# A graph network with an fp8 feed-forward part on one core: the last maximum, the last product and the order of steps 0 to 3

### What is the reference?

```python
def hypergraph_conv(x, adj, W, b):
    H = (adj != 0); w = adj[:, 0, :]                 # 512 x 512 mask, edge weights
    Dn, Be = 1 / (H @ w), 1 / H.sum(axis=1)          # 0 where the sum is 0
    m = Be * (H.T @ (x @ W.T))
    return Dn * (H @ m) + b
def gnn(x):                                          # x normalised by rows
    h = layer_norm(relu(hypergraph_conv(x, adj, W1, b1)), gamma, beta)
    return hypergraph_conv(h, adj, W2, b2) + x
def ffn(v, weight):                                  # v normalised by rows
    s = 448 / max(|v|)                               # over all graphs and rows
    q, wq = fp8(v * s), fp8(weight.T * w_scale)
    return (q @ wq.T) / (s * w_scale)
x = x + gnn(layernorm(x)); out = x + ffn(layernorm(x))
```

### Which lines change?

Behind the last graph, the mean of each row tile is taken as soon as the tile is there; ScalarE takes the mean off into a tile of its own, VectorE reduces its absolute values and multiplies the maxima by the inverse deviation. The absolute values of the feed-forward part are taken without the scale, which the rounding term then applies. The last product runs in two halves of the sum, its result is added by VectorE in two halves of the rows, and one store follows; the subtraction of the last graph's second half comes behind the output of graph 13. Twelve transposes without a use follow the product of graph 13. The number of graphs accumulated in memory stays nine. In steps 0 to 3 some work of GpSimd and VectorE changes its place, and the inverse degrees stay in PSUM.

```diff
 # GpSimd
             def v_inverse_std(g):
-                pool.wait_ge(v_moments, g + 1)
+                pool.wait_ge(v_moments, g + 1 if g < G - 1 else G - 1 + TILES)
...
             nc.gpsimd.tensor_tensor(w2g, w2_raw, gamma_row..., ALU.mult)
+            x_inverse_std(1)
             pool.wait_ge(beta_in, 16)
             nc.gpsimd.tensor_tensor(w2b, w2_raw, beta_row..., ALU.mult)
             def step(n):
-                if n == 0:
-                    x_inverse_std(1)
...
-                if n > 1 and live(n + 1):
+                if n > 2 and live(n + 1):
                     u_low(n + 1)
                 if 0 < n < G:
                     xw_low(n - 1, 0)
                     xw_low(n - 1, 1)
                 if 0 < n < G:
                     r_low(n, 0)
-                if n < 2:
+                if n < 3:
                     u_low(n + 1)
 # ScalarE
+            def centre_last(t):
+                act.wait_ge(v_moments, G + t)
+                nc.scalar.activation(last_neg_mean[:, t:t + 1], v_mv[:, t, 0:1], ACT.Copy, scale=-1.0)
+                act.wait_ge(last_neg_mean_done, t + 1)
+                nc.scalar.activation(centred[:, t, :], x1[:, G - 1, t, :], ACT.Identity, bias=last_neg_mean[:, t:t + 1])
...
+                if n == G + 1:
+                    for t in range(TILES):
+                        centre_last(t)
-            act.wait_ge(ffn_scales_done, 1)
             def ffn_abs(n):
-                nc.scalar.activation(q_abs[n % 2], vT_banks[n % 2]..., ACT.Abs, scale=ffn_scale[:, 8:9])
+                nc.scalar.activation(q_abs[n % 2], vT_banks[n % 2]..., ACT.Abs)
...
                 if live(n):
                     ffn_abs(n)
+                if n == 1:
+                    for t in range(TILES):
+                        normalise_v(G - 1, t)
 # VectorE
             def degrees(n):
-                now = dinv_first[:, :] if n == 0 else dinv
-                nc.vector.scalar_tensor_tensor(now, deg, 0.0, deg_inv[:, :], ALU.is_gt, ALU.mult)
+                nc.vector.scalar_tensor_tensor(dinv, deg, 0.0, deg_inv[:, :], ALU.is_gt, ALU.mult)
-                if n > 0:
-                    nc.vector.tensor_scalar(dinv2[n % 2][:, :], now, dinv_mul[:, 1:2], None, ALU.mult)
-                nc.vector.tensor_scalar(dinv1[:, :], now, dinv_mul[:, 0:1], None, ALU.mult)
+                if n == 0:
+                    nc.vector.tensor_scalar(dinv_first[:, :], dinv, 1.0, None, ALU.mult)
+                else:
+                    nc.vector.tensor_scalar(dinv2[n % 2][:, :], dinv, dinv_mul[:, 1:2], None, ALU.mult)
+                nc.vector.tensor_scalar(dinv1[:, :], dinv, dinv_mul[:, 0:1], None, ALU.mult)
-            def largest_v_from_x1(g):      # maximum and minimum of x1, then scale, shift, |.|
+            def last_mean(t):
+                nc.vector.bn_aggr(v_mv[:, t, :], v_six[:, t, :])
+            def largest_centred(t):
+                nc.vector.tensor_reduce(largest[:, t:t + 1], centred[:, t, :], AX.X, ALU.max, apply_absolute_value=True)
+            def largest_last_v():
+                link(nc.vector.tensor_tensor(largest[:, :], largest[:, :], v_rstd[:, :], ALU.mult))
+                nc.vector.tensor_reduce(v_amax[:, G - 1:G], largest[:, :], AX.X, ALU.max)
-            def apply_scale_of_w2():
+            def bias_of_xw():
                 link(nc.vector.tensor_scalar(bias_mul[:, :], w_inv[:, 1:2], X_SCALE, None, ALU.mult))
-                link(nc.vector.tensor_scalar(dinv_mul[:, 1:2], w_pow2[:, 1:2], 1.0 / X_SCALE, None, ALU.mult))
-                nc.vector.tensor_scalar(dinv2[0][:, :], dinv_first[:, :], dinv_mul[:, 1:2], None, ALU.mult)
                 nc.vector.tensor_scalar(beta_w2[:, :], bias_bank, bias_mul[:, :], None, ALU.mult)
                     if n == 1:
+                        bias_of_xw()
                         finish_w2()
-                        apply_scale_of_w2()
+                        link(nc.vector.tensor_scalar(dinv_mul[:, 1:2], w_pow2[:, 1:2], 1.0 / X_SCALE, None, ALU.mult))
                     degrees(n)
...
                 if n == 1:
                     ffn_magnitude()
+                    nc.vector.tensor_scalar(dinv2[0][:, :], dinv_first[:, :], dinv_mul[:, 1:2], None, ALU.mult)
...
                     for t in range(TILES):
                         add_o(n, t)
+                        if n == G and t > 0:
+                            last_mean(t - 1)
+                        if n == G and t > 1:
+                            largest_centred(t - 2)
                         if n == G:
                             v_stats(n - 1, t)
-            v_aggregate(G - 1)
-            largest_v_from_x1(G - 1)
+            last_mean(TILES - 1)
+            largest_centred(TILES - 2)
+            largest_centred(TILES - 1)
+            largest_last_v()
...
-                nc.vector.tensor_scalar(q_rounder[n % 2], q_abs[n % 2], ROUND_FLOOR * ROUND_UP, None, ALU.max)
+                nc.vector.tensor_scalar(q_rounder[n % 2], q_abs[n % 2], ffn_scale[:, 8:9], ROUND_FLOOR * ROUND_UP, ALU.mult, ALU.max)
+            def last_out(q):
+                dve.wait_ge(last_y_psum, q + 1)
+                row = x1[:, G - 1, 2 * q:2 * q + 2, :]
+                nc.vector.scalar_tensor_tensor(row, last_y[:, 2 * q:2 * q + 2, :], ffn_scale[:, 7:8], row, ALU.mult, ALU.add)
                 ffn_sum(n)
-                if n < ADDED + 2 or n == G - 1:
+                if n < ADDED + 2:
                     ffn_subtract(n)
...
+            ffn_subtract(G - 1)
             ffn_plain_out(G - 2)
-            ffn_plain_out(G - 1)
+            last_out(0)
+            last_out(1)
 # TensorE
+            def last_product():
+                pe.wait_ge(q_low_done, G)
+                pe.wait_ge(q_sum_done, G)
+                for k in range(DT):
+                    if k == 1:
+                        pe.wait_ge(q_last_done, 1)
+                    for t in range(TILES):
+                        nc.tensor.matmul(last_y[:, t, :], qT[(G - 1) % 2][:, k, PART * t:PART * (t + 1)], wq[:, k, :], ...)
...
-                if live(n - 1):
+                if 0 < n < G:
                     product(n - 1)
+                if n == G - 2:
+                    pe.wait_ge(q_sum_done, G - 1)
+                    for _ in range(12):
+                        nc.tensor.transpose(bank[4][:, 0:PART], ident[:, :], ident[:, :])
+            last_product()
```

More of the change, by code:

```diff
@@ L123, in adjacency_gnn_then_fp8_ffn @@
         v_var, v_rstd, v_neg_mean, v_shift = small(TILES), small(TILES), small(TILES), small(TILES)
-        v_amax, extremes = small(G), small(2, TILES)
+        v_amax, largest, last_neg_mean = small(G), small(TILES), small(TILES)
         w_amax, w_amax_all, w_safe, w_pow2, w_inv, w_mul = small(4), small(4), small(4), small(4), small(4), small(4)
@@ L192, in adjacency_gnn_then_fp8_ffn @@
         vT_banks = [psum[:, 4 + 2 * p:6 + 2 * p, :] for p in range(2)]
-        y_banks = [psum[:, 2 * (g % 2):2 * (g % 2) + 2, :] for g in range(G - 1)] + [vT_banks[(G - 2) % 2]]
+        y_banks = [psum[:, 2 * (g % 2):2 * (g % 2) + 2, :] for g in range(G - 1)]
+        last_y = psum[:, 4:8, 0:D]
+        centred = h[:, 2:4, :].rearrange("p a f -> p (a f)").rearrange("p (k d) -> p k d", k=TILES)
         ffn_amax_bank = bank[0]
@@ L234, in adjacency_gnn_then_fp8_ffn @@
             sem("v_six_done"), sem("v_moments"), sem("v_var_done"), sem("v_rstd_done"), sem("v_shift_done"), sem("v_done"), sem("v_amax_done"))
-        extremes_done = sem("extremes_done")
+        largest_done = sem("largest_done")
         row_amax_done, row_amax_T, ffn_scales_done = sem("row_amax_done"), sem("row_amax_T"), sem("ffn_scales_done")
@@ L238, in adjacency_gnn_then_fp8_ffn @@
             sem("vT_psum"), sem("q_abs_done"), sem("q_rounder_done"), sem("q_sum_done"), sem("q_low_done"), sem("q_high_done"))
-        q_last_done = sem("q_last_done")
+        q_last_done, last_y_psum = sem("q_last_done"), sem("last_y_psum")
+        last_neg_mean_done, centred_done = sem("last_neg_mean_done"), sem("centred_done")
         y_psum, y_done, x1_stored, out_added, out_done, out_stored = (
@@ L330, in _ @@
             for g in range(ADDED, G):
-                sp.wait_ge(out_done, g - ADDED + 1)
+                sp.wait_ge(out_done, g - ADDED + 1 + (g == G - 1))
                 sp.dma_start(out_dram[g], x1[:, g, :, :]).then_inc(out_stored, 16)
@@ L478, in _ @@
                     wait(pool, y_psum, n - 1)
-                    pool.wait_ge(q_rounder_done, min(n + 2, G))
+                    if n < G - 1:
+                        pool.wait_ge(q_rounder_done, n + 2)
                     nc.gpsimd.tensor_tensor(qT[n % 2][:, 0, :], q_sum[n % 2][:, 0:C], q_rounder[n % 2][:, 0:C], ALU.subtract).then_inc(q_low_done, 1)
@@ L538, in normalise_v @@
                                      bias=v_shift[:, t:t + 1], scale=v_rstd[:, t:t + 1]).then_inc(v_done, 1)
+            def centre_last(t):
+                act.wait_ge(v_moments, G + t)
```

(57 more changed lines are left out.)

### What did one profiled run look like?

The page is one execution under the profiler, slowest core; times in us unless marked ns, Lnnn a source line. Parts: engine busy times, 40 slices in busy tenths (PEclk is TensorE's granted clock), DMA queues, the critical chain, the costliest instruction groups (busy, mean ns, idle before and its releaser), DMA issues.

```text
span 477.5 us, 9994 instructions
## 1 busy us (share of the span) xinstructions
PE 441.5 (92%) x3484; PEld 327.0 (68%) x3484; DVE 370.5 (78%) x1046; ACT 336.6 (70%) x724; POOL 359.8 (75%) x406
## 2 busy tenths in 40 slices
PE   3888999999999999999999999999999999948873
PEld 2455866777777777777777686868686776737652
DVE  5889887878787868686868687778777666688996
ACT  2686859696878787868687778787877758436850
POOL 4966698979797878888797979797979765114894
PEclk9999999999999999999999999999999999987998
DMA  7865729393948575685657484648353333100997
GB/s 265 277 154 142 193 45 239 71 256 54 235 76 234 77 213 98 185 126 157 152 134 177 124 183 107 145 95 170 73 137 53 81 35 63 26 1 0 189 231 288
DMA packets 112851, 66.37 MB, mean 139 GB/s; under 512 B 103952, under 2 KB 104848, under 8 KB 110752
## 3 DMA queue, kind: packets, MB, share of 16 engines
q1 hardware_dynamic: 111472, 60.97, 53.6%
q0 software_dynamic: 1296, 4.72, 5.2%
q10 hardware_dynamic: 32, 0.03, 0.0%
HBM read 27.43 MB, written 13.11 MB: 85 GB/s over the span
## 4 chain that ended last, share of the span: by engine, by line
PE 72%; DVE 11%; POOL 9%; issue 5%; ACT 1%; DMA 1%; SPq 0%; POOLq 0%; DVEq 0%; ACTq 0%
PE banks L1135 10%; PE banks L1206 5%; PE banks L1224 5%; PE banks L1262 5%; PE banks L1208 5%; PE banks L1207 5%; PE banks L1263 5%; PE banks L1225 5%; PE banks L1189 5%; PE banks L1215 5%; PE banks L1214 5%; PE banks L1216 5%; PE banks L1190 5%; DVE r_parts L1096 3%; DVE H L1092 1%
## 5 line engine op out<-in xcount | busy, mean ns | idle before, releaser
L418 POOL TENSOR_TENSOR r_parts<-h,r_parts 128x512 f16<-128x512 f32 x64 | 74.0, 1158 | 51.7 <-ACT r_parts L552 51.6
L1206 PE MATMUL banks<-w_hi,rT_hi 128*128 128x256 f16 x256 | 69.8, 273 | 2.5 <-DVE beta_w L941 1.3
L1207 PE MATMUL banks<-w_lo,rT_hi 128*128 128x256 f16 x256 | 69.8, 273 | 0.0
L1208 PE MATMUL banks<-w_hi,rT_lo 128*128 128x256 f16 x256 | 69.8, 273 | 0.0
L857 DVE SCALAR_TENSOR_TENSOR h<-banks,rows,b_all 128x512 f32<-128x512 f32 x64 | 47.6, 749 | 27.9 <-PE banks L1216 27.9
L1135 PE MATMUL banks<-u_hi,H 128*128 128x257 f16 x256 | 56.2, 277 | 1.9 <-POOL u_lo L366 1.9
L1135 PE MATMUL banks<-u_lo,H 128*128 128x256 f16 x256 | 55.4, 273 | 0.0
L524 ACT ACTIVATE m_hi<-banks,rows 128x256 f16<-128x256 f32 x64 | 30.0, 473 | 35.0 <-DVE rows L798 35.0
L1224 PE MATMUL banks<-rT_lo,H 128*128 128x256 f16 x240 | 53.3, 273 | 1.2 <-POOL rT_lo L414 1.2
L537 ACT ACTIVATE v<-x,rows 128x256 f32<-128x256 f32 x64 | 34.5, 590 | 27.0 <-POOL rows L410 27.0
L1225 PE MATMUL banks<-rT_lo,H 128*128 128x256 f16 x240 | 53.3, 272 | 0.0
(11 more groups left out here) (192 smaller groups left out, 1213.3 us busy)
## 6 DMA issues: line engine op xcount, KB each, us to landing
v<-in_adj_dram SPq DMA_DIRECT2D x16, 1024.0 KB, 6.3
x<-in_x_dram SPq DMA_DIRECT2D x16, 512.0 KB, 7.1
out_dram<-x SPq DMA_DIRECT2D x16, 512.0 KB, 7.8
out_dram<-x POOLq DMA_DIRECT2D x9, 512.0 KB, 7.1
v<-in_L_gnn_W_dram SPq DMA_DIRECT2D x2, 512.0 KB, 5.4
rT_hi<-r_parts SPq DMA_TRANSPOSE x64, 3.9
rT_lo<-r_parts SPq DMA_TRANSPOSE x64, 2.5
b_all<-in_L_gnn_b_dram SPq DMA_DIRECT2D x1, 256.0 KB, 7.4
```

Of the source, the lines that this page charges most:

```text
L418: nc.gpsimd.tensor_tensor(r_lo[:, t, :], h[:, t, :], r_hi[:, t, :], ALU.subtract).then_inc(r_lo_done, 1)
L1206: nc.tensor.matmul(dst, rT_hi[:, t, k, :], w2_hi[:, k, :], start=(k == 0), stop=False)
L1207: nc.tensor.matmul(dst, rT_hi[:, t, k, :], w2_lo[:, k, :], start=False, stop=False)
L1208: ins = nc.tensor.matmul(dst, rT_lo[:, t, k, :], w2_hi[:, k, :], start=False, stop=(k == FT - 1))
```

### What were the times without the change?

| what | us |
|---|---|
| median of 3 runs (lowest, highest) | 479.36 (478.63, 479.74) |
| the profiled execution's own time | 479.34 |
| its span | 477.5 |
| PE busy | 441.5 (92%) |
| DVE busy | 370.5 (78%) |
| POOL busy | 359.8 (75%) |
| ACT busy | 336.6 (70%) |

### Did it help?

The edit hardly moved the run time (-0.26%).

The changed kernel took 477.56 us (median of 20 runs, 475.89 to 479.02), the kernel before 478.62 us in as many runs (477.86 to 479.74). The ratio is 0.9974, 95% interval 0.9966 to 0.9982: faster by 1.06 us, where 2.8 us was forecast. The profiled execution took 477.56 us, its span is 475.8 us.

The account below looks back on a forecast made before the run. TensorE was taken to set the time through the sixteen graph steps, VectorE's chain and pace afterwards. Gains of 1.2 + 0.8 + 0.4 + 0.4 = 2.8 us took 479.4 to 476.5 us, range 474.6 to 478.2.

Parts of the forecast that it names:

- The bias of step 1: Step 1: TensorE's 1.3 us wait for beta_w2 goes because VectorE makes it first; counted as 1.2 us gained.
- other waits: Early steps: other waits of TensorE may take over from the two removed, so only 1.2 and 0.8 us were counted.
- The low part of xw in step 2: Step 2: TensorE's 1.2 us wait for xw_lo shrinks because GpSimd's u_low of about 2 us comes later; 0.8 us gained.
- The earlier inverse deviation: Early steps: x_inverse_std(1) moved earlier on GpSimd counts nothing, because another GpSimd product then lies beside make_u.
- The maximum and the scale: Behind the last edge sums: reductions and abs leave the chain, means and scale products join it; net gain 0.4 us.
- the 1.4 us of means and reductions between the additions: Behind the last edge sums: means and two reductions between additions delay the last moment by about 1.4 us.
- The rounding term: Feed-forward part: no cost counted in the sum; 0.44 us for 1024 bf16 elements was the known time.
- the way to a slower end: The rounder loses its speed with a second scalar: 1.1 us sixteen times, ending near 487 us; slower had chance 0.07.
- The end: Last output, 1.28 us, is split and an output replaces the subtraction: about 0.4 us gained, slightly more at full clock.

### Why the gain was smaller than predicted

The main cause of the measured 1.06 us (ratio 0.9974) is the order of VectorE's work in step 1: the bias of the second convolution is now made ahead of the low part of W2 and of a small product that took 1.11 us, so TensorE no longer stands 1.3 us for it. With the new order of steps 0 to 3 alone the kernel took 478.13 us beside 478.71 us. The bias was not moved alone; it is what is left of that order. The two moves on GpSimd (the low part of a later graph's input later, the inverse deviation of the next one's earlier) cost nothing when each was put back (ratios to before of 0.9965 and 0.9973, with 0.9974 for the whole change), and the inverse degrees in PSUM shorten a product of step 0 behind which VectorE stood 1.27 us for GpSimd in the kernel before. The new part behind the last graph, alone, took 478.69 beside 478.89 us, which its interval (0.9985 to 1.0004) doesn't tell from nothing: it wins about 1.0 us ahead of the first rounding term and 0.7 us at the last outputs, and pays 0.8 to 0.9 us for a slower rounding term and, in some executions, up to 0.9 us at the last store. How often the last store is slow can't be told from one trace of each kernel, so what this part is worth on average stays open.

- *Direction and range.* Faster was forecast, and 477.56 us lies in 474.6 to 478.2. The gain was 2.8 us in the forecast and 1.06 us on the chip. The forecast started from 479.36 us, the median of three runs; 20 runs give 478.62 us. That the time lies in the range is owed to its width of 3.6 us: of the forecast's terms one was worth nothing, one was too large, and a cost was left out.
- *The bias of step 1, forecast 1.2 us.* The mechanism was right, the term too large. Counted from GpSimd's first product with gamma to the first addition of step 1, the traces show 37.78 us before and 36.99 after, 0.8 us less; in four kernels with parts of the change undone, but this one kept, it was 36.71 to 37.16 us. What took the rest is the DMA transposes of r. They leave one queue one behind the other, about 1.3 us each, and in four of the six traces with the new order one of them held the queue for 1.96 to 2.40 us and TensorE waited 0.4 to 0.9 us for them. In the other two traces TensorE shows no such wait, and 0.92 and 1.07 us were won. What makes a transpose slow, the runs don't show. With the new order alone the lead was lost altogether in the traced execution (37.93 us): there TensorE waited the 0.9 us, and GpSimd had also stood 0.47 us for VectorE behind the gamma product, because step 0 was late. The forecast allowed for "other waits" with 0.1 us; it did not look at what arrives next.
- *The low part of xw in step 2, forecast 0.8 us.* This step failed. TensorE's wait of 1.2 us in all was put down to the low part of a later graph's input (u_low), which stood on GpSimd ahead of the low part of xw (xw_low). But GpSimd also waits for ScalarE's copy of xw, which stands behind two normalisations that wait for GpSimd's own shift. With u_low out of the way GpSimd was idle for 1.72 us until that copy. With u_low put back in its old place TensorE's second product with xw_lo started 4.64 us behind the shift instead of 4.63, and the kernel took 477.09 us, a ratio to before of 0.9965. An engine's busy time ahead of a late product is not what made it late if a second input comes as late.
- *The earlier inverse deviation, forecast nothing.* Right, and for the reason given: with it put back the kernel took 477.61 us against 477.56 (ratios to before 0.9973 and 0.9974), because with the early one VectorE's products meet a long product of GpSimd. The Trainium skill, page "SBUF — State Buffer", section "Who interferes with whom", says that a VectorE operation in a two-port mode and a GpSimd operation exclude each other for the whole instruction. The trace agrees, with four products in 2.79 us beside GpSimd's and 1.40 us without it.
- *The maximum and the scale, forecast 0.4 us.* Too small: 9.48 us became 8.49, and 8.34 to 8.51 in five other traces. (The forecast's own terms, 1.12 us less for abs, 0.5 more for two products and 0.3 more for a later maximum, give 0.3.) The term that was mis-sized is the 1.4 us of means and reductions between the additions: the last moment came only 0.45 us later, counted from the first addition. The means cost nothing there, as the third addition starts 0.85 us behind the second with and without one; the two reductions put in 0.36 and 0.29 us; and behind the last statistic one mean is left of four, 0.2 us less. So the maximum came 0.37 us earlier and not 0.3 later. Abs left the chain and the two products of scales came onto it as forecast: from the reduction of the spread maximum to the first term it is 1.35 us instead of 2.11.
- *The rounding term, forecast at no cost.* This step failed too. The forecast had its full loss of speed as the way to a slower end, 1.1 us each time, which didn't come; but it counted nothing for a small one. With a multiplication by a scalar from memory ahead of the maximum each of the 16 takes 479 instead of 428 ns, 0.8 us in all. With that multiplication taken out the stretch from the first term to the last sum was 39.57 us, against 40.51 us with it at a nearly like clock: 0.9 us, which is about what the last part gained ahead of it. That kernel took 476.56 us; its interval (0.9944 to 0.9976) agrees, but overlaps that of the whole change.
- *The end, forecast 0.4 us and a little more at the full clock.* From the last sum to the last output 6.30 us became 5.57. Without the twelve transposes it was 6.03 us, so the clock gives about 0.46 us and the order 0.27. The store that follows took 3.04 and 3.11 us with the old last part and 3.12 to 3.90 us with the new one; whether that is a cost of the change or chance stays open.

### What carries over to other kernels?

Before a wait is counted as a gain, look up when every other input of the waiting instruction arrives; the second latest is the bound, and here it was a queue of DMA transposes, for which TensorE then stood 0.4 to 0.9 us in four of six traces. An operation that runs once per tile on the engine that sets the pace should be counted with its change in nanoseconds times the number of tiles: 0.05 us in 16 terms ate most of what the whole reduction ahead of them had won. When executions of one kernel spread by 3 us, read leads from a mark behind the inputs' arrival, look whether anything else was late at that mark, and compare several traces before a difference of half a microsecond is given a cause.

### What was not expected of the hardware?

A product of 4 elements per partition on VectorE, from SBUF to SBUF, took 0.98 us before, beside GpSimd's product with beta, and ended when that one did (22.92 and 22.90 us):

```profile
20.55 2.35 POOL L438 TENSOR_TENSOR x<-v 128x1024 f32<-128x1024 f32 x1
...
21.94 0.98 DVE L821 TENSOR_SCALAR rows<-rows 128x4 f32<-128x4 f32 x1
```

The product of 1.11 us ahead of beta_w2 was of the same kind and ended at 38.52 us, when a GpSimd product ended at 38.49 us. With its input in PSUM the first of the two took 0.21 us beside the same product after the change, so an estimate from these rows puts about 0.9 of the 1.3 us that TensorE waited for the bias down to this meeting:

```profile
22.02 0.21 DVE L837 TENSOR_SCALAR rows<-banks,rows 128x4 f32<-128x4 f32 x1
```

TensorE's granted clock at the start of the feed-forward part differs between executions of nearly the same code: its first product took 1.06 to 1.21 us in three traces and 1.67 to 1.92 us in five, and the stretch behind it was up to 0.7 us longer for it. The runs don't show what decides.
